# A cross-attention and quantised FFN kernel: transposes that carry the scaling, a DMA transpose for the down weights, and a new order

## The chip, the cores and the metric

The kernel runs on one core of a Trainium2 chip. The metric is the device time of one execution in microseconds (us), lower is better; three runs of the kernel before are given, and one further execution was recorded by the hardware profiler.

Engine names in profile rows: PE is the matrix engine (TensorE), PEld its weight loads, DVE is VectorE, ACT is ScalarE, POOL is GpSimd, SP is SyncE (here it only issues DMAs). A name with a q behind it (SPq, ACTq) is the engine's instruction stream that issues DMAs.

## The reference, cut to what matters

```
# x (4, 256, 256), ctx (4, 256, 128), weights gate and up (704, 256), down (256, 704)
query = ctx @ Wq.T + bq ; key = ctx @ Wk.T + bk
attention = softmax(query @ key.T)
x = x + layernorm(x) @ attention.T            # the attention part
xf = layernorm(x)
# the FFN part: everything is rounded to fp8 with one scale a row, then scaled back
qx, sx, sc = quantise(xf[:, up_idx])          # fp8(row / scale), scale = peak of the row / 448
g = qx*sx @ (qgate*w_scale).T * sc ; u = the same with up      # gate/up weights rounded per row too
t = silu(g[:, down_idx]) * u[:, down_idx]
qt, st, sct = quantise(t[:, down_idx])
y = qt*st @ (qdown*d_scale).T * sct
x = x + y
```

## The kernel before

The work has four batches b of 256 tokens, that is eight tiles i of 128 tokens. Every engine runs a hand-written list of calls in order; semaphores tie the lists together. Names of the calls are those of the helper functions in the code.

**Attention.** SP and ACT issue the loads. `project_q`, `project_k` make q and k for two batches at a time (lines 1096, 1104), `scores(b)` their product (1113), DVE takes `score_max`, ACT `exps`, DVE `reciprocal_of_z` and `spread_of_z`: the latter writes a diagonal matrix that holds the reciprocal of the softmax sum. `transpose_att(b)` (1129) is an ordinary fp32 product of the attention block with that diagonal, which transposes and divides at once; ACT evacuates it (`evac_attT`); `attend(b)` (1140) multiplies with x, and DVE's `residual(b)` (746) gives x1.

**Rounding to fp8.** A value is rounded by adding a grid number to it (a power of two far above it, so that the addition drops the bits below the fp8 grid) and subtracting the grid again. So every quantised tensor has three steps: find the grid (`grids_*`, `exponents_up`/`floor_up`), add it (`add_grid_*`), subtract it (`subtract_*`, on POOL).

**Gate and up weights** come in six chunks k of 128 hidden rows. `peak_of_up` (810, two chunks at a time), `scale_up` (541, ACT), `add_grid_up`, `subtract_up` (390, POOL, to bf16), `dequantise(k)` (555, ACT: the rounded weight times its row's peak, in fp32), `transpose_up(k)` (1178, PE, a transpose with the identity, in bank_a), `evac_up` (562, ACT, the high part w_hi), `split_up` (865, DVE, the rest w_lo). The next `transpose_up` waits for `split_up`, since all share bank_a.

**Down weights.** `grids_down`, `add_grid_down` (858), `subtract_down` (394, POOL), `transpose_down(j)` (1163 to 1166, PE), `evac_down` (546, ACT) give wdnT; POOL then issues six `scatter(k)` (340, indirect DMAs) that write its rows to DRAM in the order of the down index, and SP loads it back (314, 316) as wdnT_in_order.

**x.** `centre_x1` (519, ACT), `peak_of_x` (773), `absolute_x` (526), `grids_x` (769), `add_grid_x` (801, DVE), `subtract_x` (379, POOL), `transpose_qx(b)` (1152, PE, bf16 with the identity), `evac_qxT` (530).

**Products.** For each tile i, `gates(i)` and `ups(i)` (both 1197) are eight matmuls each, of 352 columns. `silu` (579) on ACT and `hidden(i)` (875) on DVE give t; `peak_of_t`, `absolute_t`, `grids_t`, `add_grid_t` (905), `subtract_t` (407, POOL), `transpose_t` (1227), `evac_tT`, `down(i)` (1241), `scale_y` (936), `add_residual`, store. `gates(0)` and `ups(0)` wait for the last `split_up`; `ups(i)` waits for `hidden(i-1)` and `gates(i)` for `silu(i-1)`, because there is one gate bank pair and one up bank pair. The last tile is handled in two halves. `keep_busy` (1269) and the six matmuls of the warm-up (1274) are matmuls of zeros.

```
            def transpose_up(k):
                pe.wait_ge(deq_done, k + 1)
                if k == 0:
                    pe.wait_ge(q_evac, 2)
                else:
                    pe.wait_ge(w_lo_done, k)
```

## Time and profile before

| | us |
|---|---|
| three runs: median (lowest to highest) | 81.4 (80.94 to 83.04) |
| the profiled execution, its own time | 81.4 |
| its span, first to last instruction | 79.6 |
| PE busy | 66.5 (84%) |
| DVE busy | 68.7 (86%) |
| ACT busy | 53.1 (67%) |
| POOL busy | 53.9 (68%) |

The span is 1.8 us shorter than the profiled execution's own time; that part lies around the instructions. The time of the profiled execution is also the median of the runs. Busy shares are averages over stages; a matmul's row contains its drain, so that rows of matmuls overlap and an engine that is busy by this table may still have room.

### The profile page before, as it was taken

Reading aid. Unit: us, or ns where it says so; the run is one execution under the profiler, and the core shown is the slowest. Engines: PE = TensorE matmul, PEld = TensorE weight load, DVE = VectorE, ACT = ScalarE, POOL = GpSimd, SP = SyncE. Lnnn points to the kernel's source line nnn. Section 1 sums busy time; section 2 is a strip of 40 time slices with the busy share of each in tenths; the row PEclk is TensorE's granted clock in tenths of the full one; section 3 lists DMA queues with packets and bytes.
Section 4 is the critical chain, followed back from the end, with each engine's and each line's share of the span. In section 5 each row is a group of like instructions: output and inputs, shape, how many; then the busy total and the mean of one; then the engine's idle time right before and its main releaser. Section 6 shows DMA issues by size and latency. Waiting matters only on the chain. (4 is left out here: it accounts for less than half of the span.)

```text
span 79.6 us, 1413 instructions
## 1 busy us (share of the span) xinstructions
PE 66.5 (84%) x415; PEld 52.4 (66%) x415; DVE 68.7 (86%) x176; ACT 53.1 (67%) x104; POOL 53.9 (68%) x66
## 2 busy tenths in 40 slices
PE   4929789579949895499398999979999999967896
PEld 4913073468738574376296799958888988844575
DVE  1007889999999999999999999999999999999850
ACT  0600859999989999987990757884850777744310
POOL 5000005979993999969688989999912994399950
PEclk9999999999999999999999999999999999999999
DMA  1799999900000000000011201025000003002143
GB/s 14 248 406 397 373 393 402 305 1 0 0 0 8 8 0 0 0 0 0 0 35 31 64 2 33 17 50 152 8 0 4 0 0 132 0 0 73 62 145 124
DMA packets 5239, 6.94 MB, mean 87 GB/s; under 512 B 656, under 2 KB 3600, under 8 KB 5232
## 3 DMA queue, kind: packets, MB, share of 16 engines
q1 hardware_dynamic: 4464, 5.45, 19.9%
q10 hardware_dynamic: 576, 1.05, 3.4%
q0 software_dynamic: 192, 0.36, 1.5%
q8 instruction: 3, 0.05, 0.2%
q14 instruction: 4, 0.03, 0.1%
HBM read 5.44 MB, written 1.41 MB: 86 GB/s over the span
## 5 line engine op out<-in xcount | busy, mean ns | idle before, releaser
L407 POOL TENSOR_TENSOR q_t<-sum_t,grid_t 128x704 bf16<-128x704 f32 x7 | 10.7, 1534 | 5.8 <-DVE sum_t L905 5.8
L386 POOL TENSOR_TENSOR sum_w<-sum_w,grid_w 128x512 f32<-128x512 f32 x5 | 6.2, 1254 | 10.9 <-ACT sum_w L541 10.9
L579 ACT ACTIVATE act_g<-gate_ps,rowscale 128x704 f32<-128x704 f32 x8 | 6.8, 846 | 8.1 <-PE gate_ps L1197 8.1
L1197 PE MATMUL gate_ps<-w_hi,qxT 128*128 128x352 f32 x32 | 10.8, 340 | 1.5 <-issue 1.4
L1197 PE MATMUL up_ps<-w_hi,qxT 128*128 128x352 f32 x32 | 10.7, 337 | 0.1
L1197 PE MATMUL up_ps<-w_lo,qxT 128*128 128x352 f32 x32 | 10.3, 323 | 0.0
L1197 PE MATMUL gate_ps<-w_lo,qxT 128*128 128x352 f32 x32 | 10.2, 322 | 0.0
L810 DVE TENSOR_REDUCE peak_w<-wup_sb 128x4 f32<-128x1024 f32 x3 | 3.6, 1216 | 5.6 <-DMA wup_sb<-w_gate_up_dram 5.6
L593 ACT ACTIVATE tT<-bank_b 128x768 bf16<-128x768 bf16 x7 | 5.7, 808 | 3.8 <-PE bank_b L1227 3.8
L1140 PE MATMUL bank_c<-attT,xT 128*128 128x256 f32 x32 | 7.7, 385 | 0.2 <-DVE x L746 0.2
L340 POOL DMA_INDIRECT wdnT_order<-wdnT,idx_sb x6 | 6.4, 1062 | 1.8 <-issue 1.6
L1197 PEld LDWEIGHTS gate_ps<-w_hi,qxT 128*128 128x128 f32 x32 | 6.0, 188 | 2.1 <-issue 1.6
L875 DVE TENSOR_TENSOR t_sb<-up_ps,act_g 128x704 f32<-128x704 f32 x8 | 7.1, 887 | 0.2
L880 DVE TENSOR_REDUCE peak_t<-t_sb 128x1 f32<-128x704 f32 x8 | 7.0, 877 | 0.0
L390 POOL TENSOR_TENSOR q_w<-sum_w,grid_w 128x512 bf16<-128x512 f32 x6 | 6.9, 1163 | 0.2
L905 DVE SCALAR_TENSOR_TENSOR sum_t<-t_sb,s_t,grid_t 128x704 f32<-128x704 f32 x7 | 6.5, 947 | 0.3
L1197 PEld LDWEIGHTS up_ps<-w_hi,qxT 128*128 128x128 f32 x32 | 6.0, 188 | 0.7 <-issue 0.4
L1140 PEld LDWEIGHTS bank_c<-attT,xT 128*128 128x128 f32 x32 | 5.8, 190 | 1.1 <-issue 0.4
L586 ACT ACTIVATE abs_t<-t_sb 128x704 bf16<-128x704 f32 x8 | 6.3, 790 | 0.1
L1178 PE MATMUL bank_a<-ident,sum_w 128*128 128x128 f32 x24 | 3.7, 278 | 3.2 <-DVE w_lo L865 3.0
L1197 PEld LDWEIGHTS gate_ps<-w_lo,qxT 128*128 128x128 f32 x32 | 6.0, 188 | 0.0
L1197 PEld LDWEIGHTS up_ps<-w_lo,qxT 128*128 128x128 f32 x32 | 6.0, 188 | 0.0
(109 smaller groups left out, 183.5 us busy)
## 6 DMA issues: line engine op xcount, KB each, us to landing
wup_sb<-w_gate_up_dram ACTq DMA_DIRECT2D x4, 256.0 KB, 5.3
xT<-x_t_dram SPq DMA_DIRECT2D x2, 512.0 KB, 8.5
x_sb<-x_dram SPq DMA_DIRECT2D x4, 256.0 KB, 9.5
out_dram<-x_sb SPq DMA_DIRECT2D x8, 128.0 KB, 1.7
wdn_sb<-w_down_dram SPq DMA_DIRECT2D x1, 704.0 KB, 8.8
ctx_sb<-ctx_t_dram SPq DMA_DIRECT2D x2, 256.0 KB, 5.5
wup_sb<-w_gate_up_dram SPq DMA_DIRECT2D x2, 256.0 KB, 5.7
wdnT_in_order<-wdnT_order SPq DMA_DIRECT2D x1, 320.0 KB, 3.0
```

What stands on the lines that cost most here:

```text
L340: nc.gpsimd.indirect_dma_start(out=wdnT_order, out_offset=bass.IndirectOffsetOnAxis(ap=idx_sb[0:fresh[k], k:k + 1], axis=0), in_=wdnT[0:fr ...
L386: nc.gpsimd.tensor_tensor(sum_w[:, k], sum_w[:, k], grid_w[:, k], ALU.add).then_inc(sum_w_done[k], 1)
L390: nc.gpsimd.tensor_tensor(q_w[:, k], sum_w[:, k], grid_w[:, k], ALU.subtract).then_inc(q_w_done, 1)
L407: nc.gpsimd.tensor_tensor(q_t[:, i % 2], sum_t[:, i % 2], grid_t[:, i % 2], ALU.subtract)\
L579: nc.scalar.activation(halves(act_g[:, i % 3]), gate_ps[:, :, 0:IH], ACT.Silu, scale=rowscale[:, i:i + 1]).then_inc(silu_done, 1)
L586: nc.scalar.activation(abs_t[:, i % 2], t_sb[:, i % 2], ACT.Abs, scale=GRID)\
L593: nc.scalar.activation(tT[:, i % 2], tT_ps, ACT.Copy).then_inc(tT_evac, 1)
L875: nc.vector.tensor_tensor(halves(t_sb[:, i % 2]), up_ps[:, :, 0:IH], halves(act_g[:, i % 3]), ALU.mult).then_inc(t_done, 1)
L880: nc.vector.tensor_reduce(peak_t[:, i:i + 1], t_sb[:, i % 2], AX_X, ALU.max, apply_absolute_value=True).then_inc(peak_t_done, 1)
L905: nc.vector.scalar_tensor_tensor(sum_t[:, j], t_sb[:, j], s_t[:, col], grid_t[:, j], ALU.mult, ALU.add)\
L1140: last = nc.tensor.matmul(xm_ps[:, j], xT[:, b, c, j * P:(j + 1) * P], attT[:, b, c], start=(c == 0), stop=(c == NC - 1))
L1197: last = nc.tensor.matmul(ps[:, h, 0:IH], qxT[:, b, c, j * P:(j + 1) * P].bitcast(F32R), w[:, c, a, h * IH:(h + 1) * IH].bitcast(F32R), st ...
```

## The change

Four computations are done differently, and all five lists of calls are reordered.

**Gate and up weights.** `dequantise` is gone. ACT's new `spread_of_w(k)` writes, for each half a, a 128x128 diagonal matrix of the row peaks, and `transpose_up(k)` becomes an ordinary fp32 product of the rounded weight (now kept in fp32, in the place of sum_w) with that diagonal. `peak_of_up` works on one chunk at a time.

**x.** `add_grid_x` (DVE) and `subtract_x` (POOL) are gone. POOL's new `spread_of_sx(b)` writes a diagonal of the row scales, and `quantise_x(b)` on PE does scaling, adding and subtracting in PSUM while it transposes. Its accumulation bank is fp32 now.

**Down weights.** `transpose_down` (PE) and `evac_down` (ACT) are gone. SP issues two DMA transposes of the rounded weights, padded to 768 columns, straight to wdnT; POOL's `scatter(0)` waits for both.

**PE filler.** `keep_warm(4)` (four matmuls of zeros) stands ahead of `scores(0)`, and ten calls of `keep_clock(2)` (two matmuls of zeros each) stand between the second projections and `quantise_x(0)`; the first of them waits for both k evacuations.

**Loads.** ACT issues wqk, up 0, 2, 4; SP issues ctx 0, x 0, up 1, up 3, ctx 1, xT 0, down, x 2, up 5, x 1, x 3, xT 1 and the index.

```diff
-            def add_grid_x(b):
-            def subtract_x(b):
+            def spread_of_sx(b):
+                pool.wait_ge(s_x_done, b + 1)
+                after("ident")
+                for j in range(LT):
+                    i = LT * b + j
+                    last = nc.gpsimd.tensor_scalar(spread_sx[:, b, j], ident[:, :], s_x[:, i:i + 1], 1.0, ALU.mult,
+                                                   ALU.mult)
+                last.then_inc(spread_sx_done, 1)
-            def transpose_qx(b):
-                pe.wait_ge(q_x_done, b + 1)
+            def quantise_x(b):
+                pe.wait_ge(xc2_done, b + 1)
+                pe.wait_ge(spread_sx_done, b + 1)
+                pe.wait_ge(grid_x_done, b + 1)
...
+                for c, j in blocks:
+                    nc.tensor.matmul(qxT_ps[:, c, j * P:(j + 1) * P], xc2[:, b, j, c * P:(c + 1) * P],
+                                     spread_sx[:, b, j], start=((c, j) == blocks[0]), stop=False)
+                for c, j in blocks:
+                    nc.tensor.matmul(qxT_ps[:, c, j * P:(j + 1) * P], grid_x[:, b, j, c * P:(c + 1) * P],
+                                     identb[:, :], start=False, stop=False)
+                for c, j in blocks:
+                    last = nc.tensor.matmul(qxT_ps[:, c, j * P:(j + 1) * P], grid_x[:, b, j, c * P:(c + 1) * P],
+                                            minus_identb[:, :], start=False, stop=((c, j) == blocks[-1]))
-            def dequantise(k):
-                act.wait_ge(q_w_done, k + 1)
+            def spread_of_w(k):
+                act.wait_ge(consts_ready, 1)
                 act.wait_ge(peak_w_done, k // 2 + 1)
                 for a in range(2):
-                    last = nc.scalar.activation(deq_w[:, k, a], q_w[:, k, a], ACT.Copy, scale=peak_w[:, k, a:a + 1])
+                    last = nc.scalar.activation(spread_w[:, k, a], ident[:, :], ACT.Copy, scale=peak_w[:, k, a:a + 1])
             def transpose_up(k):
-                pe.wait_ge(deq_done, k + 1)
+                pe.wait_ge(q_w_done, k + 1)
+                pe.wait_ge(spread_w_done, k + 1)
...
-                        last = nc.tensor.transpose(wuT_ps[:, c, a], deq_w[:, k, a, c * P:(c + 1) * P], ident[:, :])
+                        last = nc.tensor.matmul(wuT_ps[:, c, a], q_w[:, k, a, c * P:(c + 1) * P], spread_w[:, k, a],
+                                                start=True, stop=True)
-            def evac_down(j):
+            def transpose_down(j):
+                sp.wait_ge(q_d_done, j + 1)
+                sp.dma_start_transpose(wdnT[:, :, j * P:(j + 1) * P], q_d[:, j, :]).then_inc(wdT_in, 16)
             def scatter(k):
                 if k == 0:
                     pool.wait_ge(idx_in, 16)
-                    pool.wait_ge(wdT_evac, NC)
+                    pool.wait_ge(wdT_in, 16 * NC)
+            def keep_clock(n):
+                pe.wait_ge(k_evac, 2)
+                for _ in range(n):
+                    nc.tensor.matmul(bank_b[:, 0, 0:P], warm_w[:, :], warm_w[:, :], start=True, stop=True)
```

PE between the second attention product and the last `transpose_up` but one, in the kernel before (bank_a<-ident,sum_w is a transpose of up weights, bank_b<-identb,q_d one of down weights, up_ps one of attention weights, bank_c the attention product):

```order
L1178 MATMUL bank_a<-ident,sum_w 128x128 x4
L1140 MATMUL bank_c<-attT,xT 128x256 x4
L1129 MATMUL up_ps<-spread_rz,att 128x128 x4
L1178 MATMUL bank_a<-ident,sum_w 128x128 x4
L1163 MATMUL bank_b<-identb,q_d 128x128 x5
L1164 MATMUL bank_b<-identb,q_d 64x128
L1166 MATMUL bank_b<-identb,q_d 64x128
L1140 MATMUL bank_c<-attT,xT 128x256 x4
L1178 MATMUL bank_a<-ident,sum_w 128x128 x4
L1129 MATMUL up_ps<-spread_rz,att 128x128 x4
```

The same place on PE in the changed kernel (bank_b<-warm_w are the matmuls of zeros of `keep_clock`, spread_w is the new diagonal):

```order
L1145 MATMUL bank_c<-attT,xT 128x256 x4
L1277 MATMUL bank_b<-warm_w 128x128 x2
L1178 MATMUL bank_a<-spread_w,sum_w 128x128 x4
L1134 MATMUL up_ps<-spread_rz,att 128x128 x4
L1277 MATMUL bank_b<-warm_w 128x128 x4
L1178 MATMUL bank_a<-spread_w,sum_w 128x128 x4
L1145 MATMUL bank_c<-attT,xT 128x256 x4
L1178 MATMUL bank_a<-spread_w,sum_w 128x128 x4
L1134 MATMUL up_ps<-spread_rz,att 128x128 x4
L1277 MATMUL bank_b<-warm_w 128x128 x4
L1178 MATMUL bank_a<-spread_w,sum_w 128x128 x4
```

The down transposes have left PE, and filler stands between the up transposes.

POOL from its first subtraction of the down weights to the first of t, in the kernel before (q_d down weights, q_x x, wdnT_order a scatter, q_t the FFN's hidden values):

```order
L394 TENSOR_TENSOR q_d<-sum_d,grid_d 128x704
L379 TENSOR_TENSOR q_x<-sum_x,grid_x 128x512
L367 TENSOR_TENSOR rstd<-ve,minus_half 128x4
L373 TENSOR_TENSOR rowscale<-rstd,peak_x 128x2 x2
L340 DMA wdnT_order<-wdnT,idx_sb 704x256 x2
L379 TENSOR_TENSOR q_x<-sum_x,grid_x 128x512
L340 DMA wdnT_order<-wdnT,idx_sb 704x256 x2
L379 TENSOR_TENSOR q_x<-sum_x,grid_x 128x512
L400 TENSOR_TENSOR yscale<-rowscale,peak_t 128x1
L340 DMA wdnT_order<-wdnT,idx_sb 704x256
L361 TENSOR_SCALAR ve<-mv 128x4
L407 TENSOR_TENSOR q_t<-sum_t,grid_t 128x704
```

The same stretch of POOL in the changed kernel:

```order
L405 TENSOR_TENSOR q_d<-sum_d,grid_d 128x704
L389 TENSOR_TENSOR rowscale<-rstd,peak_x 128x2
L405 TENSOR_TENSOR q_d<-sum_d,grid_d 128x704
L389 TENSOR_TENSOR rowscale<-rstd,peak_x 128x2
L413 TENSOR_SCALAR spread_sx<-ident,s_x 128x128 x4
L356 DMA wdnT_order<-wdnT,idx_sb 704x256 x5
L413 TENSOR_SCALAR spread_sx<-ident,s_x 128x128 x2
L428 TENSOR_TENSOR q_t<-sum_t,grid_t 128x704
```

Five scatters stand in one row now, behind the diagonals of batches 1 and 2 and ahead of the diagonal of batch 3 and of the first subtraction of t.

PE in the product stage of the changed kernel, between `gates(3)` and `ups(3)` (bank_d is the bank of `quantise_x(2)`), where the kernel before had one row of four bf16 transposes of batch 2 ahead of `gates(3)`:

```order
L1198 MATMUL gate_ps<-w_lo,qxT 128x352
L1159 MATMUL bank_d<-spread_sx,xT 128x128 x4
L1162 MATMUL bank_d<-identb,grid_x 128x128 x4
L1165 MATMUL bank_d<-minus_identb,grid_x 128x128 x4
L1198 MATMUL up_ps<-w_hi,qxT 128x352
```

A row of four matmuls became three rows of four, and `down(2)` (not shown) moved from ahead of `ups(7)` to behind it.

## Rows read from the trace of the kernel before

**Rows 1.** Windows of the whole core: the middle stage, the product stage.
```profile
core 0: us, PE busy (x) PEld busy (x) DVE busy (x) ACT busy (x) POOL busy (x), PEclk, DMA share, GB/s
14.80:39.30 24.50, 19.03 (x118) 15.14 (x119) 24.50 (x78) 23.33 (x55) 20.73 (x22) 1.00 0.05 13
39.30:67.30 28.00, 26.88 (x183) 23.64 (x184) 27.21 (x63) 18.29 (x28) 22.26 (x25) 1.00 0.13 37
```

**Rows 2.** A group of the page: mean ns of one, idle before, releaser.
```profile
L810 DVE TENSOR_REDUCE peak_w<-wup_sb 128x4 f32<-128x1024 f32 x3 | 3.6, 1216 | 5.6 <-DMA wup_sb<-w_gate_up_dram 5.6
```

**Rows 3.** Timeline of PE and PEld, middle stage: start, us, engine, line, operation.
```profile
14.77 0.97 PEld L1129 LDWEIGHTS up_ps<-spread_rz,att 128*128 128x128 f32 x8 [1.69 <-issue]
18.06 1.89 PE L1140 MATMUL bank_c<-attT,xT 128*128 128x256 f32 x8
19.79 1.03 PE L1113 MATMUL gate_ps<-kT,qT 128*128 128x256 f32 x4
23.18 0.42 PEld L1178 LDWEIGHTS bank_a<-ident,sum_w 128*128 128x128 f32 x4 [1.47 <-issue]
36.08 0.48 PEld L1163 LDWEIGHTS bank_b<-identb,q_d 128*128 128x128 bf16 x5
36.84 0.23 PEld L1152 LDWEIGHTS bank_d<-identb,q_x 128*128 128x128 bf16 x4
```

**Rows 4.** Timeline of PE, end of the product stage and first filler.
```profile
63.37 0.32 PE L1197 MATMUL gate_ps<-w_hi,qxT 128*128 128x352 f32 x1
...
64.66 0.51 PE L1227 MATMUL bank_b<-identb,q_t 128*128 128x128 bf16 x6
65.00 0.92 PE L1241 MATMUL bank_c<-wdnT_in_order,tT 128*128 128x256 bf16 x6
65.86 0.43 PE L1197 MATMUL up_ps<-w_hi,qxT 128*128 128x352 f32 x1
...
67.25 0.51 PE L1227 MATMUL bank_b<-identb,q_t 128*128 128x128 bf16 x6
67.60 1.11 PE L1269 MATMUL gate_ps<-warm_w 128*128 128x128 f32 x8
```

**Rows 5.** Timeline of PE, the warm-up.
```profile
1.06 2.93 PE L1274 MATMUL gate_ps<-warm_w 128*128 128x128 f32 x12 [1.06 <-DVE warm_w L945]
```

**Rows 6.** Timeline of DVE: the grid of x added, the peak behind it, the last hidden, a scaling.
```profile
34.27 1.02 DVE L801 SCALAR_TENSOR_TENSOR sum_x<-xT,s_x,grid_x 128x256 f32<-128x256 f32 x2
35.22 0.67 DVE L773 TENSOR_REDUCE peak_x<-xT 128x2 f32<-128x512 f32 x1
67.45 0.89 DVE L875 TENSOR_TENSOR t_sb<-up_ps,act_g 128x704 f32<-128x704 f32 x1
70.63 0.48 DVE L936 SCALAR_TENSOR_TENSOR y_sb<-bank_a,yscale,down_scale 128x256 f32<-128x256 f32 x1
```

**Rows 7.** Timeline of ACT: dequantising four halves, one evacuation of down weights.
```profile
19.61 1.71 ACT L555 ACTIVATE sum_w<-q_w,peak_w 128x256 f32<-128x256 bf16 x4
36.95 0.81 ACT L546 ACTIVATE wdnT<-bank_b 128x768 bf16<-128x768 bf16 x1 [0.47 <-PE bank_b L1166]
```

**Rows 8.** Timeline of POOL: a 128x128 operation, the down weights rounded, two scatters.
```profile
1.55 0.29 POOL L427 CAST identb<-ident 128x128 bf16<-128x128 f32 x1
...
33.09 1.52 POOL L394 TENSOR_TENSOR q_d<-sum_d,grid_d 128x704 bf16<-128x704 f32 x1
...
38.63 1.19 POOL L340 DMA_INDIRECT wdnT_order<-wdnT,idx_sb  x1 [0.71 <-issue]
40.12 1.09 POOL L340 DMA_INDIRECT wdnT_order<-wdnT,idx_sb  x1 [0.30 <-issue]
```

**Rows 9.** DMA issues: size and median us from issue to landing.
```profile
xT<-x_t_dram SPq DMA_DIRECT2D x2, 512.0 KB, 8.5
out_dram<-x_sb SPq DMA_DIRECT2D x8, 128.0 KB, 1.7
wdnT_in_order<-wdnT_order SPq DMA_DIRECT2D x1, 320.0 KB, 3.0
```

More of the change, by code:

```diff
@@ L277, in build @@
         out_ready = [sem(f"out_ready{i}") for i in range(T)]
-        sum_x_done = [sem(f"sum_x_done{b}") for b in range(B)]
+        spread_sx_done = sem("spread_sx_done")
         sum_d_done = [sem(f"sum_d_done{j}") for j in range(NC)]
@@ L435, in _ @@
             add_grid_up(2)
+            add_grid_up(5)
             add_grid_up(3)
@@ L794, in grids_x, with peak_of_up @@
                 last.then_inc(grid_x_done, 1)
-            def add_grid_x(b):
-                dve.wait_ge(grid_x_done, b + 1)
-                for j in range(LT):
-                    i = LT * b + j
-                    last = nc.vector.scalar_tensor_tensor(sum_x[:, b, j], xc2[:, b, j], s_x[:, i:i + 1],
-                                                          grid_x[:, b, j], ALU.mult, ALU.add)
-                last.then_inc(sum_x_done[b], 1)
-            def peak_of_up(p):
-                pair = slice(2 * p, 2 * p + 2)
-                dve.wait_ge(wup_in[2 * p], 16)
-                dve.wait_ge(wup_in[2 * p + 1], 16)
-                nc.vector.tensor_reduce(peak_w[:, pair], wup_sb[:, pair], AX_X, ALU.max,
+            def peak_of_up(k):
+                dve.wait_ge(wup_in[k], 16)
+                nc.vector.tensor_reduce(peak_w[:, k], wup_sb[:, k], AX_X, ALU.max,
                                         apply_absolute_value=True).then_inc(peak_w_done, 1)
@@ L1028, in _ @@
             scales_t(0)
+            peak_of_x(3)
+            reciprocal_x(3)
             hidden(1)
@@ L1269, in keep_busy, with keep_warm @@
                     nc.tensor.matmul(gate_ps[:, 0, 0:P], warm_w[:, :], warm_w[:, :], start=True, stop=True)
+            def keep_clock(n):
+                pe.wait_ge(k_evac, 2)
+                for _ in range(n):
+                    nc.tensor.matmul(bank_b[:, 0, 0:P], warm_w[:, :], warm_w[:, :], start=True, stop=True)
+            def keep_warm(n):
+                for _ in range(n):
+                    nc.tensor.matmul(scores_ps[0][:, 0, 0:P], warm_w[:, :], warm_w[:, :], start=True, stop=True)
             pe.wait_ge(warm_ready, 2)
-            for _ in range(WARM_UP):
-                nc.tensor.matmul(scores_ps[0][:, 0, 0:P], warm_w[:, :], warm_w[:, :], start=True, stop=True)
+            keep_warm(WARM_UP)
             place_ident()
+            project_q(0)
             project_k(0)
-            project_q(0)
+            keep_warm(4)
             scores(0)
             scores(1)
+            project_k(1)
             project_q(1)
-            project_k(1)
+            keep_clock(2)
+            keep_clock(2)
             transpose_att(0)
+            keep_clock(2)
+            keep_clock(2)
             spread()
+            attend(0)
             transpose_att(1)
-            attend(0)
             scores(2)
+            scores(3)
             transpose_up(0)
-            scores(3)
+            attend(1)
+            keep_clock(2)
             transpose_up(1)
-            attend(1)
             transpose_att(2)
+            keep_clock(2)
+            keep_clock(2)
             transpose_up(2)
-            transpose_down(0)
             attend(2)
@@ L1296, in _ @@
             transpose_att(3)
+            keep_clock(2)
+            keep_clock(2)
             transpose_up(4)
+            keep_clock(2)
+            quantise_x(0)
+            transpose_up(5)
             attend(3)
-            transpose_down(1)
-            transpose_qx(0)
-            transpose_up(5)
             gates(0)
             ups(0)
-            transpose_qx(1)
             gates(1)
+            quantise_x(1)
             ups(1)
@@ L1308, in _ @@
             ups(2)
-            transpose_qx(2)
             gates(3)
+            quantise_x(2)
+            ups(3)
             transpose_t(0)
-            ups(3)
             gates(4)
-            transpose_qx(3)
             ups(4)
             transpose_t(1)
+            quantise_x(3)
             gates(5)
-            down(0)
             ups(5)
             transpose_t(2)
+            gates(6)
+            down(0)
             down(1)
-            gates(6)
             ups(6)
@@ L1325, in _ @@
             transpose_t(3)
+            ups(7)
+            keep_busy(0)
             down(2)
-            ups(7)
             transpose_t(4)
-            keep_busy(0)
+            down(3)
             keep_busy(1)
-            down(3)
+            keep_busy(2)
             transpose_t(5)
```

302 lines of the change are left out of this document (142 added, 160 removed).

## The prediction

> **What bounds the kernel now.** I read the windows first, because shares over the whole span hide stages. In the middle stage, from the first attention transpose (14.8) to the first product (39.3), DVE is busy for all 24.5 us and ACT for 23.3 [rows 1]: the vector engines are full there. 
>
> - Four fp32 matmuls of 128 columns stand as eight records, their weight loads take 0.97; four fp32 transposes with the identity stand as four, 0.42; four bf16 ones 0.23 [rows 3].
> - An attention product starts 1.73 ahead of the next group, so its eight records of 256 columns take 0.22 each; a score pair has four, 0.87. A transposing of down weights takes from 36.08 to 36.84, 0.76 [rows 3].
> - A product of eight takes 1.29 (63.37 to 64.66) or 1.39 (65.86 to 67.25), mean 1.34; a transposing of t 0.34; a `down` 0.86 [rows 4].
>
> From the first attention transpose to the end of `ups(7)`, PE then has: attention transposes 4x0.97 = 3.9, `spread` 0.5 (four such records), scores 1.7, attention products 6.9, up transposes 6x0.42 = 2.5, down transposes 1.5, x 4x0.23 = 0.9, products 16x1.34 = 21.4, t 4x0.34 = 1.4, `down(0)` to `down(2)` 2.6. That is 43.4 of the 52.5 us between 14.77 and 67.25 [rows 3, 4]; PE waits for the other 9.1, of which 7.3 lie ahead of the first product (work of 17.2 in 24.5) [rows 1]. PE has room in the middle stage, and little in the product stage. `hidden(7)` starts on DVE at 67.45, as soon as `ups(7)` is out [rows 6]; the tail follows from there.
>
> **The change, part by part.**
>
> *DVE.* `add_grid_x` goes: a pair takes 34.27 to 35.22, 0.95, so 3.8 us leave DVE [rows 6]. One batch of it stood ahead of the first product; the new list also puts `peak_of_x(1)`, `residual(3)` and `bn_stats2(3)` behind the last `split_up`, some 2.2 more. `gates(0)` needs that `split_up`, so DVE alone would free it about 3 us earlier. The halves of `peak_of_up` cost the same in sum (1.216 for two chunks [rows 2]).
>
> *ACT.* `dequantise` goes, 6x0.86 = 5.1 us, and `evac_down`, 1.6 [rows 7]. Added are twelve copies of 128x128. No row of ACT has this form; the nearest is half of 128x256, 0.43 each; nothing and 0.43 are the bounds, 0 to 5.1 in sum, and I take 0.3 each, 3.7. ACT gains 3.0, and evacuates the last up chunk some 2 us earlier.
>
> *POOL.* `subtract_x` goes, four times a 128x512; eight 128x128 operations come. The nearest row is a cast of that form, 0.29 [rows 8]; I take 0.4 each, 0.3 to 0.8 as bounds. POOL has slack and is no term.
>
> *PE* gets the work that the others lose. Up transposes become fp32 products: 6x(0.97-0.42) = +3.3. `quantise_x` is four fp32 products and eight bf16 ones, 0.97+0.46 = 1.43 instead of 0.23: 4x1.20 = +4.8, three quarters of it in the product stage. Down transposes go, -1.5. Of the ten `keep_clock(2)` eight stand behind the first attention transpose: 32 records at 0.12 (0.97 for eight of this form [rows 3]), +3.9. `down(2)` moves behind `ups(7)`, -0.9. The sum is 43.4+3.3+4.8-1.5+3.9-0.9 = 53.0. Ahead of `gates(0)` it is 17.2+3.3+1.2-1.5+3.9 = 24.1, behind it 28.9.
>
> *The filler.* It costs its 3.9 unless PE would wait there anyway. What could it give? A clock that would otherwise fall. The rows show no fall after the start: granted 1.00 in both stages [rows 1], and eight filler records take 1.11 at 67.6 [rows 4] against 2.93 for twelve in the warm-up [rows 5], which is nearly twice as long each. So only the start runs at half pace, though no clock column says so. I count the gain as nothing. The Trainium skill (TensorE: Matmul & The Clock Gate, What's actually happening) has the throttled clock as the default and lets activity release it; by that, filler in the gaps would pay, but the stage that it fills shows no slow row, and the sum would be the same.
>
> *The start.* DVE waits 5.6 us for the first up chunks [rows 2], and both lists begin DVE's work near 5.9, when x 0 instead of up 0 and 1 has to be there. Postponing chunk 5's peak (0.6) and filling the 0.7 gap before the second peak bring the first attention transpose forward, by 0.3 to 1.3 us; but two `keep_clock(2)` pairs stand ahead of it and need the second k evacuation. I take 0.9: it starts at 13.9.
>
> *The sum.* With no wait at all PE reaches `gates(0)` at 13.9+24.1 = 38.0 and the end of `ups(7)` at 38.0+28.9 = 66.9, only 0.35 ahead of 67.25. The vector engines would free `gates(0)` at about 36.5 to 37.5: the bound moves to PE. Some waits stay (the up transposes share a bank with `evac_up` and `split_up`, `ups(i)` waits for `hidden(i-1)`); of 9.1 I keep 0.7, bounds 0 and 3. So `ups(7)` ends at 67.6, +0.35. In the tail `scale_y(2)` now stands behind `hidden(7)`, a row of 0.48 [rows 6], of which I count 0.2, since the last `scale_y` wait for PE anyhow. Together +0.55 on the profiled execution's own 81.4 (79.6 of span and 1.8 around it), which is also the median: 81.9.
>
> *The down weights.* No DMA transpose is in the trace. In the new order the second half is rounded by about 38.4 (1.52 [rows 8] behind DVE's addition, which stands just ahead of the last `split_up`). `scatter(0)` stands behind the diagonal of batch 2, which needs `residual(3)` and is ready near 41.1, so 2.7 us of transfer are free. Behind it stand five scatters at some 1.4 (1.49 from one to the next [rows 8]), the diagonal of batch 3 and `subtract_t(0)`: 7.0+0.8+1.5. PE wants the latter's result at 38.0+8x1.34+2x1.43 = 51.6, so the transfer may last 3.9. Bounds from the nearest transfers: 1.7 for a 128 KB store and 8.5 for 512 KB in the full start; I take 3.0, the load of 320 KB from the same stage [rows 9], since 192 KB go with empty queues. It is hidden then, with 0.9 to spare.
>
> The Trainium skill (VectorE: DVE Perf Modes, The three transpose paths) speaks against this: it gives the DMA crossbar 1309 ns for one 128x128 bf16 block, where TensorE takes 390. If the six blocks of a half went one behind another, that would be an estimated 7.9 us, 4.0 past the slack, and the sum would be 85.9. No transfer of this trace can show it.
>
> **Rivals.**
>
> *A, faster: the vector engines stay the bound and their savings are kept.* For it: DVE has no idle time in the middle stage, and 3.8 us leave it. If the diagonal products cost what transposes cost, PE has (6+4)x0.55 = 5.5 less, fits in behind the others, and `hidden(7)` comes 3.8 earlier less some 1 us of new waits: 81.4-2.8+0.2 = 78.8. Against it: the same form stands as eight records in the trace, and the filler isn't free.
>
> *B, slower: the DMA transpose is long and holds POOL.* From 3.9 us on each microsecond is paid whole, since POOL's scatters stand ahead of `spread_of_sx(3)` and of `subtract_t(0)`, and PE, DVE's `grids_t(2)` and ACT's `silu(4)` (through `rowscale(2)`) wait behind these. With 6 us it gives 84.0, with 8.5 us 86.5. For it: two-byte elements, and POOL's five scatters in a row. Against it: the queues are empty.
>
> *C, slower: PE is full and still waits.* Before, PE waited 2.2 us in the product stage. If about 2.5 us of waits stay in both stages, the end of `ups(7)` is 69.4: 81.4+2.15+0.2 = 83.7. For it: an engine without slack pays each handover in full. Against it: DVE gets slack in the product stage and should come in time.
>
> That the filler doesn't do what its name says is part of the forecast.
>
> **How the numbers follow.** Forecast 0.42, A 0.27, B 0.14, C 0.17. A difference of 2% (1.6 us) is about what a measurement of this kernel can tell from no change. The forecast's own range is 80.5 to 83.0, wholly within 2%; A lies below 79.8 nearly whole; B and C lie above 83.0 but for a small part. Faster 0.27, same 0.43, slower 0.30. The range 79.0 to 84.3 takes in the upper half of A, all of C and the shortest of B.
>
> **What would show it.** Right: PE's starts in the new profile lie without gaps from the attention transposes on; four records became eight in the up transposes; `gates(0)` near 38; DVE idle for 2 us or more in the product stage, waiting for the up products; the granted clock 1.00 as before; the DMA transpose landing within 3.9 us. Wrong: `gates(0)` ahead of 37 (then the count of PE's records or of the filler is off); a wait of `scatter(0)` for the transfer, with PE idle ahead of `transpose_t(0)`; up transposes of 0.42.

## The result, and the profile after the change

The changed kernel takes 83.59 us in the median of ten runs (82.84 to 84.43), the kernel before 82.26 (80.94 to 83.92) beside it. The ratio is 1.021, 95% interval 1.013 to 1.030: slower by about 2%. The forecast of 81.9 lay 1.7 us too low. The measured time is inside the range of 79.0 to 84.3, which was drawn to take in two rivals, and outside the forecast's own 80.5 to 83.0. As a difference to the kernel before, 0.5 us was forecast and about 1.7 measured (2.1% of some 82). Medians are over all runs; ratios and intervals leave disturbed runs out, so the two can differ a little. The profiled execution took 82.92 itself, with a span of 81.1.

The windows of the two stages after, the counterpart of [rows 1] (stretch, length, then each engine's busy time and number of records, granted clock, DMA):

```profile
core 0: us, PE busy (x) PEld busy (x) DVE busy (x) ACT busy (x) POOL busy (x), PEclk, DMA share, GB/s
13.30:37.60 24.30, 23.81 (x173) 21.90 (x172) 23.73 (x68) 21.61 (x53) 20.20 (x22) 1.00 0.12 40
37.60:68.70 31.10, 29.13 (x215) 26.88 (x215) 29.32 (x62) 18.19 (x27) 22.52 (x32) 1.00 0.19 46
37.30:69.00 31.70, 29.73 (x220) 27.46 (x218) 29.86 (x65) 18.79 (x28) 23.12 (x32) 1.00 0.19 46
```

The middle stage is as long as before (24.3 against 24.5); the product stage takes 31.1 against 28.0. So 1.5 us are won ahead of the first attention transpose (14.8 before, 13.3 now), 0.2 in the middle stage, and 3.1 lost in the product stage. That makes 1.4 of the 1.5 us between the two profiled executions; the tail is as long as before. How much of the start is the change's work is looked at below. The last row is the stretch from the last `split_up` to `hidden(7)`, on which DVE is counted below.

What stands in PE's row in the middle stage, counterpart of [rows 3] (start, length, engine, line, operation, number):

```profile
13.32 1.06 PE L1134 MATMUL up_ps<-spread_rz,att 128*128 128x128 f32 x8
...
31.72 1.13 PE L1178 MATMUL bank_a<-spread_w,sum_w 128*128 128x128 f32 x8
33.76 1.13 PE L1159 MATMUL bank_d<-spread_sx,xT 128*128 128x128 f32 x8 [0.46 <-issue]
34.72 0.39 PE L1162 MATMUL bank_d<-identb,grid_x 128*128 128x128 bf16 x4
34.95 0.39 PE L1165 MATMUL bank_d<-minus_identb,grid_x 128*128 128x128 bf16 x4
37.66 0.51 PE L1198 MATMUL gate_ps<-w_hi,qxT 128*128 128x352 f32 x1
```

Up products are eight records, 1.13 long (four and 0.63 before), and the next group starts 0.97 behind (31.72 to 32.69). The x group is 33.76 to 35.17, 1.41. `gates(0)` starts at 37.66. The count by starts had 0.97, 1.43 and 38.0.

DVE and POOL at one place of the middle stage and two of the product stage, from the timeline:

```profile
34.62 1.52 POOL L405 TENSOR_TENSOR q_d<-sum_d,grid_d 128x704 bf16<-128x704 f32 x1
34.78 2.10 DVE L863 SCALAR_TENSOR_TENSOR sum_d<-wdn_sb,s_d,grid_d 128x704 f32<-128x704 f32 x1
36.10 0.84 POOL L389 TENSOR_TENSOR rowscale<-rstd,peak_x 128x2 f32<-128x2 f32 x1
...
49.64 1.52 POOL L428 TENSOR_TENSOR q_t<-sum_t,grid_t 128x704 bf16<-128x704 f32 x1
49.98 1.39 DVE L786 TENSOR_SCALAR grid_t<-abs_t,s_t 128x704 bf16<-128x704 bf16 x1
51.54 1.79 POOL L383 TENSOR_TENSOR rstd<-ve,minus_half 128x4 f32<-128x4 f32 x1
54.13 1.54 POOL L428 TENSOR_TENSOR q_t<-sum_t,grid_t 128x704 bf16<-128x704 f32 x1
54.88 0.99 DVE L786 TENSOR_SCALAR grid_t<-abs_t,s_t 128x704 bf16<-128x704 bf16 x1
...
68.96 0.89 DVE L880 TENSOR_TENSOR t_sb<-up_ps,act_g 128x704 f32<-128x704 f32 x1
```

`grids_t` is a DVE row of 0.39. At 49.98 it takes 1.39 and ends at 51.37, 0.2 behind the end of POOL's subtraction (49.64 + 1.52 = 51.16). At 54.88 it takes 0.99 and again ends 0.2 behind POOL's row (54.13 + 1.54). A third long one, 0.96 at 65.14, stands beside POOL's `add_residual` (65.16 to 65.91). `sum_d(1)` takes 2.10 beside two rows of POOL, against 0.95 before, and POOL's power at 51.54 takes 1.79, against 1.17, with a DVE sum started 0.06 ahead of it. In the trace of before no `grids_t` starts with more than 0.1 of a `subtract_t` still to go, and all are 0.39 to 0.47. `hidden(7)` starts at 68.96 (67.45 in [rows 6]).

DVE's groups from the last `split_up` to `hidden(7)` (count, then busy us and mean ns, then idle time ahead), after:

```profile
L786 DVE TENSOR_SCALAR grid_t<-abs_t,s_t 128x704 bf16<-128x704 bf16 x6 | 4.5, 754 | 0.3 <-ACT abs_t L602 0.2
L790 DVE TENSOR_REDUCE peak_x<-xT 128x2 f32<-128x512 f32 x3 | 2.0, 678 | 0.1
L763 DVE SCALAR_TENSOR_TENSOR x<-bank_c,rstd,x_sb 128x256 f32<-128x256 f32 x2 | 0.9, 469 | 0.0
L718 DVE BATCH_NORM_STATS2 bn<-x 128x6 f32<-128x256 f32 x2 | 0.8, 418 | 0.0
```

and the same stretch of before, not shown ahead:

```profile
L801 DVE SCALAR_TENSOR_TENSOR sum_x<-xT,s_x,grid_x 128x256 f32<-128x256 f32 x6 | 2.6, 478 | 0.0
L769 DVE TENSOR_SCALAR grid_t<-abs_t,s_t 128x704 bf16<-128x704 bf16 x6 | 2.5, 409 | 0.2
L773 DVE TENSOR_REDUCE peak_x<-xT 128x2 f32<-128x512 f32 x2 | 1.3, 677 | 0.0
```

with its window:

```profile
39.20:67.50 28.30, 27.08 (x187) 23.84 (x188) 27.45 (x65) 18.39 (x28) 22.56 (x25) 1.00 0.12 37
```

Six `grid_t` took 409 ns each and now take 754: 2.0 us in sum. `sum_x` (2.6) is gone. `peak_x` has three batches instead of two, and residual and statistics of batch 3 (0.9 and 0.8) were not in this stretch.

The DMA transposes, from the table of issues and POOL's timeline:

```profile
wdnT<-q_d SPq DMA_TRANSPOSE x2, 3.0
```

```profile
42.48 1.22 POOL L356 DMA_INDIRECT wdnT_order<-wdnT,idx_sb  x1 [1.77 <-DMA wdnT<-q_d]
```

They land 2.9 and 3.1 us after the issue, where 3.0 was assumed. The second one is issued at 38.5, since `q_d(1)` (36.96 to 38.49) stands behind the long `sum_d(1)`. POOL's first scatter starts at 42.48 behind an idle time of 1.77. The landing explains it up to 41.6; the other 0.9 stays unexplained.

### The profile page after: what moved, and what is told of

Read it like the earlier page. It is cut to its first block and busy times, and to the rows that moved or that the text cites. A ratio compares the mean times of both kernels' runs of the same rounds, so it can differ in the third digit from the quotient of the medians.

```text
span 81.1 us, 1630 instructions
## 1 busy us (share of the span) xinstructions
PE 74.8 (92%) x521; PEld 64.6 (80%) x521; DVE 70.0 (86%) x172; ACT 51.8 (64%) x102; POOL 51.7 (64%) x71
## 3 DMA queue, kind: packets, MB, share of 16 engines
HBM read 5.44 MB, written 1.41 MB: 84 GB/s over the span
## 5 line engine op out<-in xcount | busy, mean ns | idle before, releaser
L397 POOL TENSOR_TENSOR sum_w<-sum_w,grid_w 128x512 f32<-128x512 f32 x5 | 5.7, 1165 | 11.2 <-DVE grid_w L782 11.2
L401 POOL TENSOR_TENSOR sum_w<-sum_w,grid_w 128x512 f32<-128x512 f32 x6 | 6.8, 1157 | 1.8 <-DVE sum_w L841 1.8
L718 DVE BATCH_NORM_STATS2 bn<-x_sb 128x6 f32<-128x256 f32 x8 | 3.0, 413 | 4.7 <-DMA x_sb<-x_dram 4.7
L1178 PE MATMUL bank_a<-spread_w,sum_w 128*128 128x128 f32 x48 | 6.7, 282 | 0.0
L1277 PEld LDWEIGHTS bank_b<-warm_w 128*128 128x128 f32 x40 | 5.0, 192 | 1.9 <-ACT kT L520 1.9
L1277 PE MATMUL bank_b<-warm_w 128*128 128x128 f32 x40 | 5.5, 277 | 1.0 <-ACT kT L520 1.0
L1178 PEld LDWEIGHTS bank_a<-spread_w,sum_w 128*128 128x128 f32 x48 | 5.8, 191 | 0.6 <-issue 0.4
```

The lines of the kernel that those rows point to most:

```text
L401: nc.gpsimd.tensor_tensor(q_w[:, k], sum_w[:, k], grid_w[:, k], ALU.subtract).then_inc(q_w_done, 1)
L1178: last = nc.tensor.matmul(wuT_ps[:, c, a], q_w[:, k, a, c * P:(c + 1) * P], spread_w[:, k, a], start=True, stop=True)
L1277: nc.tensor.matmul(bank_b[:, 0, 0:P], warm_w[:, :], warm_w[:, :], start=True, stop=True)
```

## The experiments

Two theories stood at first. **Theory 1** is the prediction's own: PE's content is the bound. **Theory 2**: the vector engines stay the bound, and DVE and POOL make each other wait in the new order. Kernels that were run together shared a chip and its runs of before, and each ratio is to these; "after" is the changed kernel.

The executions start differently (below), so I compare stages: us from the first attention transpose to `gates(0)`, and from there to `hidden(7)`, each read from the timeline of PE and DVE in the kernel's profile.

| kernel | first transpose at | to gates(0) | to hidden(7) | both |
|---|---|---|---|---|
| before | 14.80 | 24.53 | 28.12 | 52.65 |
| after | 13.32 | 24.34 | 31.30 | 55.64 |
| after again | 14.59 | 24.11 | 31.22 | 55.33 |
| no filler | 13.43 | 26.01 | 29.67 | 55.68 |
| filler twice | 14.33 | 26.38 | 30.29 | 56.67 |
| x old | 13.19 | 25.32 | 33.72 | 59.04 |
| up weights old | 13.59 | 24.44 | 31.29 | 55.73 |
| fewer x products | 13.11 | 24.33 | 31.19 | 55.52 |
| POOL's order | 14.96 | 24.11 | 31.35 | 55.46 |
| POOL's order, scatter(5) too | 14.70 | 24.10 | 32.92 | 57.02 |
| q_t in four | 13.43 | 24.33 | 33.64 | 57.97 |
| two places back | 13.84 | 24.36 | 30.81 | 55.17 |
| before, x new | 16.34 | 25.56 | 30.06 | 55.62 |
| before, down new | 14.84 | 24.51 | 28.99 | 53.50 |

**The changed kernel again**, as control.

> The changed kernel once more, as the one that the other three are compared with on the same chip. Both theories: 1.01 to 1.03 times the kernel before; in the profile the first product starts within 0.4 us of 37.7, and one or more of DVE's 128x704 bf16 grid instructions takes 0.9 us or more instead of 0.39, each while a POOL subtraction is under way.

Measured: 83.02 us, before 81.02, ratio 1.024 [1.022, 1.027]. The first attention transpose moves by 1.3 us between two executions of the same kernel, the stages behind it by 0.3. The first product starts at 38.70, outside the 0.4 expected; the long `grids_t` rows are there again, 1.38 and 0.98, each while a POOL subtraction is under way.

**No filler.**

```diff
-            keep_clock(2)        (ten times)
```

> All ten keep_clock(2) are left out of the changed kernel. Theory 1 (PE is full in the middle stage, so filler there is paid): the first product starts earlier by 0.8 to 2.5 us (not by the whole 4.8, since DVE and ACT come next), and the time falls by 0.5 to 2 us against the changed kernel. Theory 2 (the filler sits where PE would wait anyway): the first product starts within 0.3 us of where it was, and the time is the same within 0.5 us. Theory 3 (the filler holds the clock): matmul rows of the middle stage double in length, and the time rises by 1 us or more.

Measured: 83.36 us, ratio 1.026 [1.020, 1.032], the same as the control. 3.9 us of work left PE's two stages and the time did not fall. The page's clock row and PE's rows say why the middle stage even grew:

```profile
PEclk9999999999999999858999999999999999999999
```

```profile
33.91 1.94 PE L1159 MATMUL bank_d<-spread_sx,xT 128*128 128x128 f32 x8 [0.89 <-issue]
35.64 0.63 PE L1162 MATMUL bank_d<-identb,grid_x 128*128 128x128 bf16 x4
36.50 1.57 PE L1178 MATMUL bank_a<-spread_w,sum_w 128*128 128x128 f32 x8
```

The product stage is 1.6 shorter than in after (columns as in the windows above):

```profile
39.44:69.11 29.67, 29.63 (x223) 27.68 (x221) 27.48 (x63) 18.28 (x26) 21.79 (x31) 1.00 0.15 43
```

No `grids_t` meets a `subtract_t` in this stage: all take 0.39 to 0.40, 2.0 less in sum than in after. DVE is busy for 27.5 of 29.7, and now PE is full. What the slow clock cost ahead comes back here, and `hidden(7)` lies as far from the start as in after.

The Trainium skill (TensorE: Matmul & The Clock Gate, What's actually happening) has the throttled clock as the default and lets activity release it. By that, filler in the gaps should pay. The trace agrees that the clock falls without it (0.51 from 34 to 36 us). The price is about 0.5 us if 82.86 is set against 83.33 and 83.38, but the start alone scatters by more than that.

**Filler doubled.**

```diff
-            keep_clock(2)        (the eight behind the first attention transpose)
+            keep_clock(4)
```

> The eight keep_clock(2) behind the first attention transpose become keep_clock(4): 32 records more, 3.9 us of PE. Theory 1: the first product starts 3.3 to 3.9 us later, and the time rises by 3 to 4 us. Theory 2: less than 1.5 us of it is seen.

Measured: 84.23 us, ratio 1.038 [1.032, 1.044]: 1.2 us more than the control for 3.9 us of work. Its windows:

```profile
core 0: us, PE busy (x) PEld busy (x) DVE busy (x) ACT busy (x) POOL busy (x), PEclk, DMA share, GB/s
14.33:40.71 26.38, 26.38 (x206) 25.22 (x205) 23.35 (x68) 21.90 (x54) 20.49 (x22) 1.00 0.09 28
40.71:71.00 30.29, 29.77 (x223) 27.69 (x221) 28.15 (x63) 18.32 (x26) 22.14 (x32) 1.00 0.16 43
```

Now PE is full in the middle stage, which is 2.0 longer, and half of that comes back in the product stage, where `grids_t(1)` takes 0.44 instead of 1.39. With 31.3 us after has more than PE needs there, as this stage of 30.3 with the same PE work shows.

**x the old way in the new order.**

```diff
-            quantise_x(b), spread_of_sx(b)
+            transpose_qx(b), add_grid_x(b), subtract_x(b)
```

> In the changed kernel, x alone is done as before: add_grid_x on DVE, subtract_x on POOL and four bf16 transposes on PE; the rest of the change and nearly all of the order stay. PE loses 4.8 us, 3.6 of them in the product stage, DVE gains 3.8. Theory 1 (PE's work sets the product stage): the time falls by 1.5 to 3.5 us against the changed kernel. Theory 2 (DVE sets it, and its savings are what count): the time rises by 1 us or more.

Measured: 87.81 us, ratio 1.084 [1.078, 1.089]. Two rows of PE's waits (us in sum, times, longest):

```profile
PE bank_d L1167 <- POOL q_x L411: 3.4, 2, 1.9
PE up_ps L1200 <- DVE t_sb L886: 3.2, 4, 1.6
```

With the additions at these places the new order is much worse without the new x.

**Up weights the old way in the new order.**

```diff
-            spread_of_w(k)                       (ACT, 128x128)
+            dequantise(k)                        (ACT, 128x256), and transposes with ident
```

> In the changed kernel the up weights alone are done as before: dequantise on ACT, transposes with the identity on PE (4 records instead of 8 a chunk, 3.3 us less PE in the middle stage, some 1.5 us more ACT, and a chain that is longer by one ACT step). Theory 1 (PE's content in the middle stage counts): first product 1 to 3 us earlier, time lower by 1 us or more. Theory 2 (filler and diagonals only use up room that PE has, and the product stage takes up shifts of its start): time the same within 0.8 us.

Measured: 83.38 us, ratio 1.027 [1.017, 1.036]. 3.3 us of PE's work are gone from the middle stage, and it stays 24.4 long. PE's work alone does not set it; ACT is busy for 1.0 more here (22.7 against 21.7), so what does set it isn't separated.

**Fewer x products, work left out.** For batches 1 to 3 the kernel leaves out eight of the twelve products, so x isn't rounded there.

```diff
+                if b: (only the four products of grid_x with identb)
```

> Left out on purpose: for batches 1 to 3 quantise_x issues only four of its twelve matmuls (grid times identity), so x is not quantised there; every wait and every other engine's work stay. PE's product stage loses 3 x 1.2 = 3.6 us and nothing else changes. Theory 1 (PE's content there sets the time): the time falls by 2.3 to 3.6 us against the changed kernel, to 0.98 to 1.00 of the kernel before. Theory 2 (the chain over DVE and POOL sets it): less than 1 us.

Measured: 83.58 us, ratio 1.028 [1.018, 1.038]. Its product stage:

```profile
core 0: us, PE busy (x) PEld busy (x) DVE busy (x) ACT busy (x) POOL busy (x), PEclk, DMA share, GB/s
37.40:68.50 31.10, 26.45 (x179) 23.36 (x178) 29.28 (x63) 17.91 (x27) 22.52 (x32) 1.00 0.19 46
```

PE is busy for 26.45 of 31.1, 2.7 less than in after (3.6 by the count of starts), DVE for 29.28 as there. The stage is as long. In the new order Theory 1 falls by this run.

**POOL's order, two ways.** The first puts `subtract_t(0)` ahead of `scatter(4)`, the second `scatter(5)` behind `scatter(4)` as well.

```diff
+            subtract_t(0)
             scatter(4)
+            scatter(5)           (second kernel alone)
             spread_of_sx(3)
-            subtract_t(0)
```

> Changed kernel, POOL's list alone: subtract_t(0) moves from behind scatter(4) and spread_of_sx(3) to ahead of scatter(4), so that it ends before DVE's grids_t(1). Theory L (a DVE instruction that reads two SBUF inputs or runs fast on bf16 waits out a POOL instruction that began first): the long grids_t(1), 1.39 in the changed kernel's profile, is 0.39, hidden(3) starts 0.7 to 1.0 us earlier relative to the first product, PE's wait of 0.7 for it shrinks below 0.2, and the time falls by 0.3 to 1 us. Theory D (the long rows are chance or DMA traffic): the long instruction stays, the time is the same.

> As c5, and scatter(5) moves up behind scatter(4), 6 us earlier, so that the down weights are back 5 us before down(0) wants them. Theory B (the late down weights hold down(0), 0.7 us of PE in the changed kernel's profile): that wait is gone and the time falls by 0.5 us more than in c5. Theory 1 without B: the same as c5 within 0.3 us.

Measured: 83.71 us, 1.026 [1.014, 1.037], and 84.69 us, 1.024 [1.012, 1.036]: no gain from either. The waiting moved on. In the first kernel `grids_t(1)` takes 0.64 instead of 1.39 and `hidden(3)` comes 0.6 earlier behind `gates(0)`, but the next one meets the next subtraction:

```profile
55.60 1.52 POOL L428 TENSOR_TENSOR q_t<-sum_t,grid_t 128x704 bf16<-128x704 f32 x1
55.68 1.65 DVE L786 TENSOR_SCALAR grid_t<-abs_t,s_t 128x704 bf16<-128x704 bf16 x1
```

In the second:

```profile
55.95 2.31 DVE L910 SCALAR_TENSOR_TENSOR sum_t<-t_sb,s_t,grid_t 128x704 f32<-128x704 f32 x1
56.01 1.51 POOL L428 TENSOR_TENSOR q_t<-sum_t,grid_t 128x704 bf16<-128x704 f32 x1
57.57 0.78 PE L1228 MATMUL bank_b<-identb,q_t 128*128 128x128 bf16 x6 [1.71 <-POOL q_t L428]
```

`sum_t` starts 0.06 ahead of POOL's subtraction and takes 2.31 instead of 0.95: it ends 0.74 behind POOL's row. PE waits 1.7 for `q_t` behind it, and the granted clock is 0.50 from 58 to 60. This is an execution of 85.69; two in which the clock stayed at 1.00 took 83.20 and 83.28, near after's 83.59. `down(0)`, for which the move was meant, no longer waits, and nothing is won by it.

**q_t in four pieces.** A direct try at Theory 2's mechanism.

```diff
-                nc.gpsimd.tensor_tensor(q_t[:, i % 2], ...)
+                for h in range(4): nc.gpsimd.tensor_tensor(q_t[:, i % 2, cols], ...)   (176 columns)
```

> The kernel after, with subtract_t(0) to (6) on POOL each as four instructions of 176 columns instead of one of 704. If grids_t on DVE and the subtraction on POOL can't run at once, and the later one waits for the whole instruction of the other, DVE then waits for a quarter at most: the grids_t rows of 1.39, 0.99 and 0.96 us become 0.4 to 0.8, DVE's busy time falls by about 1.5 us, and the time falls by 0.5 to 1.5 us unless POOL's own starts cost more (four times an overhead of about 0.1 each). If the long rows come from something else, such as the memory or a wait for abs_t, they stay as long, and the time is that of after or above.

Measured: 85.02 us, ratio 1.040 [1.031, 1.049], a miss. The profiled execution took 85.66 with the clock at 0.50 from 58 to 60 us; two at 1.00 throughout took 84.00 and 84.61.

```profile
49.74 2.05 POOL L430 TENSOR_TENSOR q_t<-sum_t,grid_t 128x176 bf16<-128x176 f32 x4
50.10 1.31 DVE L789 TENSOR_SCALAR grid_t<-abs_t,s_t 128x704 bf16<-128x704 bf16 x1
```

Four pieces take 2.05 instead of 1.52 (0.18 for each further piece), and DVE's row is still 1.31. Its own work needs 0.39, so it waited 0.92 where a piece takes 0.51: it doesn't slip in at the next border of POOL's instructions. The long rows follow POOL's subtraction, but pieces are no cure, and PE gets `q_t` later.

**x in PSUM alone, in the order before.**

```diff
-            add_grid_x(b)                        (DVE)
-            subtract_x(b)
+            spread_of_sx(b)                      (POOL, same places)
-            transpose_qx(b)
+            quantise_x(b)                        (PE, same places)
```

> The kernel before with x rounded in PSUM and nothing else of the change: add_grid_x goes, subtract_x becomes the two diagonals at its places, transpose_qx the twelve products at its places; order, loads, up and down weights as before. DVE loses 3.8 us (2.85 of them in the product stage, where it is busy 27.45 of 28.3), PE gets 4.8 (1.2 ahead of gates(0), 3.6 in the product stage). If only the vector engines bound the product stage, as the runs with less work on PE suggest (3.6 us taken off it gave nothing), the kernel is 2 to 3 us faster than before (ratio 0.96 to 0.98). If PE's content is a bound of its own, the product stage has 16x1.34 + 3x1.43 + 4x0.34 + 3x0.86 = 29.7 us of it against 27.9 before, ups(7) ends at 68 to 69, and the ratio is 1.00 to 1.02, with DVE waiting 2 us or more for up products.

Measured: 86.17 us (84.68 to 86.84, four runs) beside 82.82 (80.97 to 83.37), a ratio of the medians of 1.040, without an interval; least against least it is 1.046. That is beyond both expectations. Its windows of the two stages, and DVE's waiting group from the page:

```profile
core 0: us, PE busy (x) PEld busy (x) DVE busy (x) ACT busy (x) POOL busy (x), PEclk, DMA share, GB/s
16.40:41.90 25.50, 19.99 (x131) 16.24 (x131) 23.81 (x76) 23.62 (x55) 20.00 (x22) 1.00 0.00 1
41.90:72.00 30.10, 29.96 (x225) 27.74 (x226) 25.46 (x57) 18.27 (x28) 19.10 (x27) 1.00 0.12 35
```

```profile
L870 DVE TENSOR_TENSOR t_sb<-up_ps,act_g 128x704 f32<-128x704 f32 x8 | 7.1, 888 | 3.1 <-PE up_ps L1196 3.1
```

The product stage has PE busy for 29.96 of 30.1 us, against an expected content of 29.7. DVE, relieved to 25.46, waits 3.1 for up products. Here Theory 1's counting holds to 0.4 us: x in PSUM lengthens the product stage by 2.0 against 28.1. The middle stage grows by 1.0, where `transpose_up(5)` now stands behind an x group of 1.44 (38.83 to 40.27) instead of 0.50. The rest, 1.5, is the start of this execution, whose eight first score records took 3.78 instead of 1.99. Without the start this part alone costs 3.0 us over both stages, as much as the whole change does (55.62 and 55.64 against 52.65).

**Down weights by DMA alone, in the order before.**

```diff
-            transpose_down(j), evac_down(j)      (PE, ACT)
+            transpose_down(j)                    (SP, behind the loads)
```

> The kernel before with the down weights turned by the two DMA transposes and nothing else of the change: PE loses 1.5 us and ACT 1.6 in the middle stage. The second half is rounded at 34.6 there, and its PE way ends at 37.8 with ACT's copy; with a landing 2.2 to 3.1 us after the issue it is there at 37 to 38 too, so scatter(0) starts at 38 to 39 as before. Vector bound: DVE's chain (split_up(5) at 38.8) does not change, the ratio is 0.99 to 1.00. If the transpose were what makes after slower (rival B), the ratio is 1.01 or more, with POOL waiting for it by 1 us or more.

Measured: 82.17 us, ratio 1.006 [0.993, 1.020]. `gates(0)` starts at 39.35 (39.33 before), and the transposes land in 2.8. No cost and no gain can be told from no change. PE's gap ahead of `gates(0)` is 1.35 in both, but here 1.5 us less of PE's work stands in this stage, and the clock fell:

```profile
core 0: us, PE busy (x) PEld busy (x) DVE busy (x) ACT busy (x) POOL busy (x), PEclk, DMA share, GB/s
38.00:40.00 2.00, 0.65 (x4) 0.68 (x4) 1.96 (x10) 1.96 (x5) 1.21 (x2) 0.92 0.00 0
40.00:42.00 2.00, 2.00 (x9) 2.00 (x8) 2.00 (x7) 1.25 (x4) 1.98 (x2) 0.50 0.21 66
42.00:44.00 2.00, 2.00 (x13) 1.87 (x12) 1.18 (x6) 0.65 (x1) 1.53 (x3) 0.73 0.00 0
```

**Two places put back.** DVE's `grids_t(1)` and `add_grid_t(1)` ahead of the peak of tile 2, and POOL's `subtract_t(0)` ahead of `scatter(4)`.

```diff
             peak_of_t(1)
-            peak_of_t(2)
             reciprocal_t(1)
-            reciprocal_t(2)
             scales_t(1)
-            scales_t(2)
             grids_t(1)
             add_grid_t(1)
             grids_x(3)
+            peak_of_t(2)
+            reciprocal_t(2)
+            scales_t(2)
```

> The kernel after, with two places put back as they stand before the change: POOL's subtract_t(0) ahead of scatter(4), and on DVE grids_t(1) and add_grid_t(1) right behind scales_t(1), with the peak and scales of tile 2 behind them. Before the change grids_t(1) and subtract_t(0) are apart; in after DVE's row takes 1.39 us, from 49.98 to 0.2 behind the end of POOL's at 51.16. If the waiting of the two engines for each other is what the new order pays, grids_t(1) starts at about 49.1, where POOL's row is out or nearly, and takes 0.4 to 0.6; q_t(0) reaches PE 0.7 to 1.5 us earlier, and the time falls by 0.5 to 1 us (ratio 1.01 to 1.02 where after stands at 1.02 to 1.025). If such a row only moves to the next meeting of the two engines, as in the run with subtract_t(0) moved alone, the long rows stand elsewhere and the time is that of after within 0.3 us. If the order costs nothing there, neither changes.

Measured: 83.02 us in six runs, before 81.58, ratio 1.015 [1.007, 1.022].

```profile
48.20 1.55 POOL L428 TENSOR_TENSOR q_t<-sum_t,grid_t 128x704 bf16<-128x704 f32 x1
49.86 0.42 DVE L786 TENSOR_SCALAR grid_t<-abs_t,s_t 128x704 bf16<-128x704 bf16 x1
...
54.27 1.53 POOL L428 TENSOR_TENSOR q_t<-sum_t,grid_t 128x704 bf16<-128x704 f32 x1
55.26 0.74 DVE L786 TENSOR_SCALAR grid_t<-abs_t,s_t 128x704 bf16<-128x704 bf16 x1
```

`grids_t(1)` starts behind POOL's row and takes 0.42, the next meeting costs 0.74 instead of 0.99. The product stage is 30.8, 0.5 less than in after, with PE busy for 29.5 of it. The ratio is the lowest of the changed kernels and within what was expected, but its interval overlaps that of after (1.013 to 1.030), so the gain isn't shown by the times. No version beat the kernel before.

## Why the prediction was nearly right in size and wrong in its bound

*The start.* 13.9 was forecast for the first attention transpose, and 13.32 measured. But it lies from 13.1 to 15.0 over the eleven profiles in the new order, with a mean of 13.9, and at 14.80, 14.84 and 16.34 in the three in the old one. One profile of each can't tell this term; the mean fits the forecast.

*PE's content.* Right in its parts: eight records in the up products, 1.41 for an x group (1.43), `gates(0)` at 37.66 (38.0), and in the kernel with x alone a product stage of 30.1 where 29.7 was counted.

*"The bound moves to PE".* This step failed for the changed kernel. In the prediction's sum it shows in the 0.7 us of waits that were kept: the two stages take 24.3 and 31.3 where 24.1 and 28.9 of PE's work were counted, 2.6 us of waits. The same PE work as in the product stage's 31.3 us fitted into 29.7 and 30.3 in the two kernels with other fillers. Taking 3.6 us from PE gave 0.1, and 3.3 in the middle stage gave nothing. `hidden(7)` comes 55.3 to 55.7 us behind the first transpose in five kernels (after, again, POOL's order, up weights old, fewer x products) whose work on PE differs by up to 3.6 us. The step does hold where DVE has no long rows: with x alone in the order before (29.96 busy of 30.1) and in the product stage of the kernel without filler (29.63 of 29.67) PE is full. So the product stage has two bounds, PE's near 29.7 and DVE's near 31.2, both above the 28.1 of before, which is why one cure alone gives little.

*DVE's term.* The prediction took 3.8 us from DVE and expected it to idle for 2 us or more in the product stage, waiting for up products; it idles for 1.8 (31.10 - 29.32), little of it for them. It forgot two things. It named the work moved behind the last `split_up`, 2.2 us, as a relief of the middle stage and never charged it to the product stage, though it takes most of what `add_grid_x` gives back there (2.6, and 0.5 of `scale_y(2)`); 2.7 came in. And it took each DVE row at its length of before, when the new order makes DVE and POOL meet: 2.0 in `grids_t` here, 1.2 in `sum_d(1)` ahead. From the end of the last `split_up` to `hidden(7)` it is 31.7 us now, 28.3 before. Of these 3.4 us, DVE's rows in sum make 1.6 (2.7 + 2.0 - 3.1), 1.0 is more idle time (31.70 - 29.86 against 28.30 - 27.45), and the rest is less overlap between its rows.

The Trainium skill (SBUF — State Buffer, Who interferes with whom) says that VectorE and GpSimd share a pair of ports under an exclusive lock: in VectorE's two-port modes whoever issues first has the pair for its whole instruction while the other blocks, and a VectorE instruction with two SBUF inputs contends with a GpSimd one that reads SBUF. The rows at 49.98 and 54.88 agree, each ending 0.2 behind POOL's. So do all fourteen rows in eight of the kernels in which a `grids_t` starts during a `subtract_t` of one piece and more than 0.2 ahead of its end: they end 0.19 to 0.21 behind it, whether they take 0.44 or 1.65. The four pieces agree less, since DVE waited for more than one of them. And not each overlap costs: before, a `sum_t` at 51.34 takes 0.94 beside POOL's power (50.76, 1.17 long).

*The filler.* Taken as a cost of 3.9 and a gain of nothing. Both were off: without it the clock falls in some executions, also in those of before, of which the prediction had one trace, and its 3.9 us lie in gaps that PE has anyway. The times with and without it are the same (1.024 and 1.026).

*ACT's copies.* 0.3 each assumed, 0.32 measured (four in 1.26 at 29.05).

*The DMA transpose.* 3.0 assumed, 2.9 and 3.1 measured. Rival B, that it holds POOL and costs, is not borne out: POOL waits 1.77, but `transpose_t(0)` waits only 0.17 for `q_t`, and the kernel with this part alone stands at 1.006. Whether the wait moves `subtract_t(0)` onto `grids_t(1)` wasn't tested.

*Tail.* +0.2 forecast, nothing measured.

*The rivals.* Rival A said the vector engines stay the bound: true for the changed kernel. But their savings were not kept, which is the other half of it. Rival C, with a chance of 0.17, has the right time, 83.7, and its reason, handovers of a full PE, is only part of it: PE waits 2.0 us in the product stage (31.10 - 29.13), because DVE and POOL come late. Its 2.2 us of waits in the product stage of before are 1.8 by the prediction's own count (9.1 less 7.3). So the measured time is within the stated range because the range took in this rival, and with the mechanism of another; that is luck more than insight.

Still open is when exactly a waiting DVE row gets in between several POOL instructions, and how much of the 2% an order with no meetings would give back. The kernel without filler bounds it: with short `grids_t` rows its product stage is 1.6 shorter than in after and 1.6 longer than before, and there PE is the limit. That stage follows a middle stage lengthened by the slow clock, so it is a hint and no proof. The two reorderings of POOL's list made new meetings.

## What to carry to other kernels

When work moves from one full engine to another, add up each engine's rows for each stage twice, with what leaves the stage and with what the new order brings into it; here 3.1 us left DVE and 2.7 came. If two engines are nearly full, removing work from one shows little. A new order of DVE and POOL can lengthen rows that nobody touched: look first at the mean of an unchanged instruction (409 to 754 ns here) when busy time rises while work was removed.
